# Gate and up in four PSUM banks, du times B in one bank, product and scan alternating

### What does this kernel compute?

```python
h = layernorm(x) * (1 + ca) + sa
xr = h @ W_in.T;  xs, res = xr[..., :d], xr[..., d:]
xc = silu(causal_conv4(xs) + conv_b)
dt, B, C = split(xc @ W_x.T)
delta = softplus(dt @ W_dt.T + b_dt);  A = -exp(A_log)
# for every step: s = exp(delta*A) * s + (delta*xc) * B;  y = sum_n(s * C)
x = x + ga * ((y * silu(res)) @ W_out.T)

h = layernorm(x) * (1 + cb) + sb
for wg, wu, wd in experts:                 # 8 experts, 128 -> 512 -> 128
    acc = acc + (silu(h @ wg) * (h @ wu)) @ wd
x = x + gb * acc
```

### What does the change do?

The gate and up products take four banks in turn in place of three. With four, gate of block b has the bank that gate of block b-2 had, and up the one of up of block b-2: gate waits for the silu of b-2, up for the FFN product of b-2. The bank comes from `dbu`: both products du times B of a unit now go to the same bank. VectorE's order in a unit becomes product, scan, product, scan in place of product, product, scan, scan; each product waits until the scan before it is done. FFN products that are put between the steps keep their positions in the list of steps.

```diff
-        f_bank = [bank(f"f{i}") for i in range(3)]
+        f_bank = [bank(f"f{i}") for i in range(4)]
         acc = bank("acc")
         du_bank = bank("du")
-        dbu_bank = [bank("dbu0"), bank("dbu1")]
+        dbu_bank = bank("dbu")
         misc = bank("misc")
@@
         def gate_bank(b):
-            return f_bank[2 * b % 3]
+            return f_bank[2 * b % 4]
 
         def up_bank(b):
-            return f_bank[(2 * b + 1) % 3]
+            return f_bank[(2 * b + 1) % 4]
@@
                 for which, to, s_done in ((0, gate_bank(b), g_ready), (1, up_bank(b), u_ready)):
                     if which == 0 and b % BLOCKS >= 2:
+                        pe.wait_ge(silu_done, NB * c + b - 1)
+                    if which == 1 and b % BLOCKS >= 2:
                         pe.wait_ge(p_ready, NB * c + b - 1)
-                    if which == 1 and b % BLOCKS >= 1:
-                        pe.wait_ge(silu_done, NB * c + b)
@@
-                if not (is_first(c) and u == 0):
-                    dve.wait_ge(scan_step, 2 * (UNITS * c + u) + m - 1)
-                nc.vector.tensor_tensor(dbu_bank[m][:], du_bank[:], b_tile[:, u % B_SLOTS, m, :],
+                if not (is_first(c) and u == 0 and m == 0):
+                    dve.wait_ge(scan_step, 2 * (UNITS * c + u) + m)
+                nc.vector.tensor_tensor(dbu_bank[:], du_bank[:], b_tile[:, u % B_SLOTS, m, :],
                                         ALU.mult).then_inc(dbu_done, 1)
@@
-                nc.vector.tensor_tensor_scan(h, h, dbu_bank[m][:], carry[:, c % CB, hf, n:n + 1], ALU.mult,
+                nc.vector.tensor_tensor_scan(h, h, dbu_bank[:], carry[:, c % CB, hf, n:n + 1], ALU.mult,
                                              ALU.add).then_inc(scan_step, 1)
@@
-                own = [lambda: dbu(c, u, 0), lambda: dbu(c, u, 1), lambda: scan(c, u, 0), lambda: scan(c, u, 1)]
+                own = [lambda: dbu(c, u, 0), lambda: scan(c, u, 0), lambda: dbu(c, u, 1), lambda: scan(c, u, 1)]
```

### What did one profiled run look like?

The page is one execution under the profiler, slowest core; times in us unless marked ns, Lnnn a source line. Parts: engine busy times, 40 slices in busy tenths (PEclk is TensorE's granted clock), DMA queues, the critical chain, the costliest instruction groups (busy, mean ns, idle before and its releaser), DMA issues. The chain is left out here.

```text
span 967.3 us, 11098 instructions
## 1 busy us (share of the span) xinstructions
PE 813.6 (84%) x2608; PEld 494.6 (51%) x2608; DVE 844.8 (87%) x1233; ACT 513.0 (53%) x787; POOL 619.6 (64%) x371
## 2 busy tenths in 40 slices
PE   6287469898898889988798879988798878996998
PEld 3032245455554555555554555555555555664786
DVE  5999987999969996999969998799969999986664
ACT  2648545654466546644556556654466556531554
POOL 5565468876759757686659768596659768954000
PEclk9689979999999999999999999999899999997999
DMA  8648636454426445364434545265344536500000
GB/s 342 210 174 306 239 119 215 151 194 158 136 108 213 149 152 195 109 219 141 150 131 160 201 142 183 71 236 180 126 161 154 195 130 196 196 0 1 11 1 12
DMA packets 42685, 149.17 MB, mean 154 GB/s; under 512 B 5216, under 2 KB 5536, under 8 KB 42016
## 3 DMA queue, kind: packets, MB, share of 16 engines
q1 hardware_dynamic: 42656, 148.84, 44.9%
HBM read 146.20 MB, written 2.62 MB: 154 GB/s over the span
## 5 line engine op out<-in xcount | busy, mean ns | idle before, releaser
L1002 POOL TENSOR_TENSOR ring<-ring,c_tile 128x1024 f32<-128x1024 f32 x121 | 295.1, 2439 | 195.8 <-DVE carry L720 192.0
L713 DVE TENSOR_TENSOR_SCAN ring<-ring,carry,dbu 128x512 f32<-128x512 f32 x256 | 320.4, 1267 | 0.0
L572 ACT ACTIVATE p_tile<-f 128x512 f32<-128x512 f32 x256 | 152.7, 599 | 291.4 <-PE f L361 289.2
L359 PE MATMUL f<-h_hi,gu_hi 128*128 128x512 f32 x512 | 237.9, 465 | 76.6 <-DVE p_tile L734 57.1
L734 DVE TENSOR_TENSOR p_tile<-f,p_tile 128x512 f32<-128x512 f32 x256 | 172.8, 675 | 73.8 <-PE f L361 70.5
L360 PE MATMUL f<-h_lo,gu_hi 128*128 128x512 f32 x512 | 210.0, 410 | 0.0
L361 PE MATMUL f<-h_hi,gu_lo 128*128 128x512 f32 x512 | 210.0, 410 | 0.0
L366 PE MATMUL acc<-p_tile,wd 128*128 128x512 f32 x448 | 202.3, 597 | 1.1 <-DVE p_tile L734 1.1
L359 PEld LDWEIGHTS f<-h_hi,gu_hi 128*128 128x128 f32 x512 | 101.0, 197 | 155.6 <-DVE p_tile L734 97.3
L703 DVE TENSOR_TENSOR dbu<-du,b_tile 128x512 f32<-128x512 f32 x256 | 169.9, 687 | 5.7 <-DMA b_tile<-bc_rows 3.0
L559 ACT ACTIVATE ring<-delta,a_neg 128x512 f32<-128x512 f32 x256 | 161.4, 711 | 20.4 <-DVE delta L686 9.8
(11 more groups left out here) (100 smaller groups left out, 682.1 us busy)
## 6 DMA issues: line engine op xcount, KB each, us to landing
b_tile<-bc_rows SPq DMA_DIRECT2D x128, 512.0 KB, 5.1
c_tile<-bc_rows SPq DMA_DIRECT2D x128, 512.0 KB, 4.2
ring<-in_w_gu SPq DMA_DIRECT2D x4, 1024.0 KB, 10.3
tok_z<-in_x SPq DMA_DIRECT2D x8, 256.0 KB, 3.6
x<-in_x SPq DMA_DIRECT2D x8, 256.0 KB, 2.6
wd<-in_w_d SPq DMA_DIRECT2D x1, 2048.0 KB, 17.7
out_tokens<-x SPq DMA_DIRECT2D x8, 256.0 KB, 2.0
p_tile<-in_conv_rows SPq DMA_DIRECT2D x1, 512.0 KB, 4.7
```

Source lines behind the costliest of these rows:

```text
L359: nc.tensor.matmul(to[:], w_hi, h2_hi[:], start=True, stop=False)
L572: nc.scalar.activation(p_tile[:, b % BLOCKS, :], gate_bank(b)[:], ACT.Silu).then_inc(silu_done, 1)
L713: nc.vector.tensor_tensor_scan(h, h, dbu_bank[m][:], carry[:, c % CB, hf, n:n + 1], ALU.mult, ALU.add).then_inc(scan_step, 1)
L1002: nc.gpsimd.tensor_tensor(hc, hc, c_tile[:, u % 4], ALU.mult).then_inc(hc_ready if is_first(c) else pool_step, 1)
```

### What were the times without the change?

| | before |
|---|---|
| median of 3 runs | 967.31 us (966.79 to 972.19) |
| the profiled execution: its own time, span | 969.13 us, 967.3 us |
| granted TensorE clock, mean | 0.952 |
| TensorE busy | 813.6 us (84%) |
| VectorE busy | 844.8 us (87%) |
| ScalarE busy | 513.0 us (53%) |
| GpSimd busy | 619.6 us (64%) |

### What did the forecast say?

VectorE was taken to set the pace where the change acts. 967.3 us before, plus 30 us for exposed waits between products and scans, minus 12 us for four gate and up banks, gave 985 us, range 967 to 1006.

### Did it help?

The kernel now needs 3.5% more time.

The changed kernel takes 1001.8 us (median of 4 runs, 1001.3 to 1004.1) against 967.1 us before: 1.035 times as long (95% interval 1.031 to 1.039), 34.7 us slower. The profiled execution took 1001.77 us over a span of 1000.0 us.

A forecast was written before the change was run, and what follows sets the result against it.

The forecast's parts named there:

- 30 us lost by waits on VectorE: VectorE's products and scans, each waiting for the end of the instruction before: 35 us of its path, 30 us counted as exposed.
- 12 us gained by the fourth bank: Gate and up matmuls on TensorE: half a block, about 0.7 us, done ahead; about 1.5 us in each of 8 chunks.
- Pairs with nothing between: Directly dependent product and scan pairs on VectorE: some 27 per chunk, about 45 in chunk 0, 0.12 to 0.25 us each.
- the long wait of VectorE for TensorE: The 7.35 us VectorE wait after a down phase: said to absorb about 4 pairs a chunk, leaving about 205, 35 us.
- The second step, from 35 to 30 us: VectorE's path: of 35 us only 30 counted as exposed, since the last chunks run without loop-register waits.
- A carry copy between product and scan: On VectorE: a carry copy or FFN product lying between a dependent pair was said to hide the cost of its wait.
- The rival: Bare pairs cost only 0.03 us, absorbed by waits; smoother spacing and deeper rotation save 2 to 3 us per chunk: about 950 us; chance of faster 0.09.
- The closing stage without scans: TensorE's stage at the end of the kernel: said to change little.
- the first term: The cost of VectorE instructions waiting for their direct predecessor: 35 us of path, 30 us exposed.

### Why was the prediction right, and where its sizes were off?

The prediction was 985 us with a range of 967 to 1006; the kernel takes 1001.8 us. The direction and the mechanism held and the time lies in the range, near its upper end; but the net loss is 34.7 us where 18 us was forecast, nearly twice as much. Two terms made the sum: 30 us lost by waits on VectorE, 12 us gained by the fourth bank.

**The main cause: VectorE instructions that wait for the one directly before them.** Giving up one dbu bank makes each product du times B wait for the scan that reads the bank, and the alternating order makes each scan wait for the product just issued. VectorE's unhindered instructions start about 0.08 us before the one before ends in the records; one that waits for its predecessor starts 0.03 to 0.15 us after that end, a few 0.22 us. In the changed kernel's loop a product holds VectorE 0.84 us until its scan starts, 0.60 before; a scan holds it 1.31 us until the next product starts, 1.19 before. One changed wait in the kernel before, with nothing moved and nothing else computed, cost 26.9 us (967.1 to 994.0 us): the first scan of each unit also waited for the second product, which in 94 of 128 units stood directly ahead of it. With order and one dbu bank changed but three gate and up banks kept, the kernel took 1011.3 us, 44.2 us more than before. With the alternating order alone (two dbu banks, three gate and up banks) it took 995.1 us; the 16.2 us between these two are the products' wait for the scan, 135 pairs at 0.12 us.

**What was predicted well.** Pairs with nothing between were counted at 235 (242 in the trace) and priced at 0.17 us from the ends and starts of the trace before. In the trace after they average 0.25 us in the loop for a scan behind its product and 0.12 us for a product behind a scan. Together: 107 scans, 60 of them in the loop at 0.25 us and 47 outside at about 0.16 us, are 22.5 us; 135 products at 0.12 to 0.17 us are about 18 us. That is some 41 us, where 235 at 0.17 us is 40. One price for all came out right as an average of cheaper and dearer pairs.

**The term that was mis-sized: what of it is exposed.** The prediction took about 40 us down to 35, because the long wait of VectorE for TensorE in each chunk would absorb four pairs ahead of it, and then to 30, because the stages outside the loop cost less per pair. Measured, this term is 44.2 us (967.1 to 1011.3 us, with three gate and up banks kept): as much as all of the pairs and a little more. Four things stand against the discount.
- The long wait absorbs only what stands between the last FFN product ahead of it and the wait. TensorE waits for FFN products to free its gate banks (57.1 us in sum before, 81.1 us with three banks and one dbu bank), so a delay ahead of that product moves the end of the wait too. In the loop that product came 22.1 us after the chunk's `h_hi` cast with three banks and one dbu bank, 21.3 us before; the wait ended 14.90 us after the product's start, 14.67 us before. Three pairs lie between the two, where four had been counted. The length of the wait (7.62 us, 7.35 us before) doesn't show them, since VectorE's work in between stayed 7.3 us: the pairs took 0.6 us and a carry copy 0.5 us more, the `du` product 1.2 us less.
- The second step, from 35 to 30 us, had no ground: 0.17 us is what the pairs inside and outside the loop took on average, so the cheaper ones were in it already.
- A carry copy between product and scan doesn't cover the scan's wait, as the prediction had it. It is short: of 34 such scans in the trace after, 21 start 0.03 to 0.08 us after the copy's end instead of before it. That is some 3 us. One of them (start us, duration us, instruction):

```profile
454.53 0.70 DVE L703 TENSOR_TENSOR dbu<-du,b_tile 128x512 f32<-128x512 f32 x1
455.14 0.16 DVE L720 COPY carry<-ring 128x2 f32 x1
455.38 1.28 DVE L713 TENSOR_TENSOR_SCAN ring<-ring,carry,dbu 128x512 f32<-128x512 f32 x1
```

- The order itself sets a scan of 1.19 us where a product of 0.60 us stood ahead of some FFN products, so TensorE can get its bank later. With the order alone, and the scans' waits that come with it, the idle time before FFN products in chunks 1 to 7 rose by 7.3 us (53.6 to 60.9 us); with one wait made longer in the old order it rose by 2.5 us. How much of it is the order's was not isolated. The prediction had only the good side of the new spacing, in its rival.

In chunks 1 to 7, where 28.8 us of the loss arose, the starts of the changed kernel add up so: products hold VectorE 19.2 us longer, scans 13.8 us, carry copies 5.6 us; idle time before FFN products is 1.7 us less; the rest comes to about -8 us in sum, mostly instructions on SBUF operands that moved either way (`du` -6.6, the LayerNorm apply -4.8, `delta` +4.3 us). Why they moved was not measured.

**The other term, four banks for gate and up.** Predicted: 12 us gained, 0.7 us at the long wait of each chunk and small waits beside it, 1.5 us per chunk. Measured: 9.5 us (1011.3 against 1001.8 us), a chunk in the loop 116.1 us with three and 114.9 us with four banks, the long wait 7.62 against 6.91 us. In the old order, with a dbu bank freed by writing the second product to SBUF, the four banks gained 10.3 us (1030.5 against 1020.2 us). This step held. The closing stage without scans, forecast as little changed, was 3.1 us shorter, with a granted clock of 0.98 there in place of 0.96; with three banks and one dbu bank it was 2.4 us shorter.

**To signal and to wait are not the same.** The Trainium skill, "VectorE: DVE Perf Modes", section "The DRAIN you can't avoid", found eight copies with a semaphore after each to take as long as with one after the last, and says that the semaphore costs nothing extra. No run here shows copies of that kind, and where an instruction signals but its successor does not wait for it, this trace agrees: products, scans and FFN products all signal, and still start 0.08 us before their predecessor's end. Read as a price of waiting too, it would have put the changed waits at nothing; there the measurement decides: one longer wait cost 26.9 us.

The rival was that the waits would be absorbed and that smoother spacing would bring the time to 950 us. It fell with the same numbers.

What stays open: the mean granted TensorE clock fell from 0.952 to 0.929, and TensorE was busy 8.4 us longer. The clock alone doesn't order the times: the changed kernel and the one with three banks and one dbu bank, both at 0.929, took 1001.8 and 1011.3 us, the one with the order alone, at 0.927, 995.1 us, and the one with the wait alone, at 0.945, 994.0 us. But the kernel before took 963.6 to 967.1 us in runs at 0.954 or 0.955 and 965.5 to 975.4 us in runs at 0.944 to 0.950, so a few us of what the first term came out larger may go with the clock. How many was not measured.

### What carries over to other kernels?

In an engine's fixed order, keep an independent instruction between one that writes a buffer and the one that must wait for it: two buffers in the order product, product, scan, scan hide what the alternation on one buffer pays, here 0.12 to 0.25 us each, some 240 times. Weigh a bank by how often its loss makes a direct wait: the bank gained 10 us for gate and up and cost 44 us where it was taken. Before counting a wait as a cushion for delays, look at what releases it; if that goes back to the delayed engine itself, the wait absorbs only the work behind that engine's last release.

### What did the runs show of the hardware?

- A wait for the directly preceding VectorE instruction costs time beyond that instruction's end, against two that merely follow each other: 0.12 us when a product waits for a scan, about 0.25 us in the loop and 0.16 us outside it when a scan waits for its product.
- Outside the loop, in the trace after, 27 of 28 second scans of a unit that follow their product directly start 0.04 us after its end, and 17 of 19 first scans 0.10 us after. A first scan has one wait more in the program (for ScalarE's exponentials); that a second wait costs the 0.07 us fits, but was not isolated. The 94 scans of the run with one wait made longer were all first scans.
- In the loop nearly all of them start 0.14 us or more after. The scan's row of the trace after shows 160 register operations of VectorE's queue at 57 ns or more, as many as there are scans in the loop, and the products have none. That such an operation stands between the wait and the scan would fit the 0.10 us that the loop adds for second scans; this was not isolated.
- A scan with both long inputs in SBUF took 1.73 us in the mean (1.25 to 3.07 us), one with its second input in PSUM 1.27 us, with GpSimd at work on SBUF tiles beside it (its adds went from 1.34 to 1.60 us in that run). The Trainium skill, "VectorE: DVE Perf Modes", section "Two Vector instructions with no wait between them", has the second SBUF tensor input read through an interface shared with GpSimd; the durations agree with that.
